# Group norm by image and quarter, images turned ahead of local attention, experts' weights turned on DVE, narrow tiles over whole blocks

**Trace summary.** One profiled execution on the slowest core, in us unless ns is written; L12 is line 12 of the kernel. 1 busy time (PEld: TensorE's weight loads), 2 busy tenths in 40 slices (PEclk: granted clock), 3 DMA queues, 4 the chain that ended last, 5 costly groups with the idle time before them and its releaser, 6 DMA issues.

```text
span 957.5 us, 24022 instructions
## 1 busy us (share of the span) xinstructions
PE 827.7 (86%) x8420; PEld 502.8 (53%) x8420; DVE 622.3 (65%) x1425; ACT 456.7 (48%) x894; POOL 409.4 (43%) x524
## 2 busy tenths in 40 slices
PE   4777899999999689969989868688979999999940
PEld 4546677777777556637778733222323333333430
DVE  0443787878788457744887865678647667666644
ACT  2042566666666434434545434444535555555520
POOL 0000455555555211100345556666666774444570
PEclk9975999999999789989998989989989999999985
DMA  7212000000006398000000041142142233222108
GB/s 197 58 53 75 14 8 11 8 11 8 11 8 109 126 339 268 3 2 2 14 19 19 21 72 27 34 69 47 32 68 53 50 60 48 40 47 34 20 3 263
DMA packets 156254, 56.29 MB, mean 59 GB/s; under 512 B 121103, under 2 KB 150617, under 8 KB 156176
## 3 DMA queue, kind: packets, MB, share of 16 engines
q1 hardware_dynamic: 142736, 45.69, 21.3%
q0 software_dynamic: 9088, 8.55, 2.7%
q10 hardware_dynamic: 4352, 1.05, 0.5%
HBM read 25.09 MB, written 28.51 MB: 56 GB/s over the span
## 4 chain that ended last, share of the span: by engine, by line
PE 30%; DMA 7%; POOL 6%; DVE 5%; issue 5%; ACT 1%; SPq 1%; ACTq 0%; POOLq 0%; DVEq 0%
PE bank L1351 17%; PE bank L1361 9%; DMA slot_x<-rows,slots 6%; POOL slot_x L1232 4%; PE bank L1369 2%; POOL chosen_out L1242 2%; DVE norm_T L1750 1%; ACT norm_T L1458 1%; DMA ex_gate_id<-slot_x 1%; PE bank L1291 1%; DVE residual L1770 1%; PE bank L1264 1%; SPq L1184 1%; DVE norm_T L1768 1%; DMA norm_T<-chosen_out 1%
## 5 line engine op out<-in xcount | busy, mean ns | idle before, releaser
L1351 PE MATMUL bank<-ex_xt,ex_w 64*114 64x512 f32 (+7 forms) x936 | 217.7, 589 | 28.1 <-DVE ex_xt L1695 13.8
L1750 DVE TENSOR_TENSOR norm_T<-norm_T,bank 114x512 f32<-114x512 f32 (+7 forms) x234 | 142.1, 630 | 101.4 <-ACT norm_T L1458 99.1
L1242 POOL DMA_INDIRECT chosen_out<-ex_out,ex_id x156 | 152.8, 979 | 119.0 <-DVE norm_T L1750 38.6
L1458 ACT ACTIVATE norm_T<-bank 114x512 f32<-114x512 f32 (+7 forms) x234 | 129.9, 558 | 95.6 <-PE bank L1351 94.5
L1232 POOL DMA_INDIRECT slot_x<-rows,slots x128 | 124.3, 971 | 110.4 <-issue 63.6
L1351 PEld LDWEIGHTS bank<-ex_xt,ex_w 64*114 64x114 f32 x936 | 76.8, 179 | 144.4 <-issue 109.0
L461 POOL TENSOR_TENSOR probs<-shifted,win_rden 128x512 f32<-128x512 f32 x64 | 66.7, 1043 | 104.6 <-DVE win_rden L655 98.0
L1361 PE MATMUL bank<-norm_T,ex_w 114*64 114x512 f32 (+7 forms) x468 | 100.2, 563 | 0.3 <-ACT ex_w L1445 0.3
L641 DVE TENSOR_REDUCE win_max<-ps_s 128x8 f32<-128x512 f32 x64 | 44.0, 687 | 36.7 <-PE ps_s L501 36.7
L1361 PEld LDWEIGHTS bank<-norm_T,ex_w 114*64 114x64 f32 x468 | 29.7, 136 | 67.1 <-issue 50.5
L1451 ACT ACTIVATE norm_T<-bank 128x512 f32<-128x512 f32 (+7 forms) x39 | 21.8, 559 | 78.2 <-PE bank L1361 78.2
(11 more groups left out here) (259 smaller groups left out, 1465.3 us busy)
## 6 DMA issues: line engine op xcount, KB each, us to landing
slot_x<-blank SPq DMA_DIRECT2D x1, 17028.0 KB, 56.4
ex_x<-slot_x SPq DMA_DIRECT2D x128, 64.0 KB
norm_T<-chosen_out SPq DMA_DIRECT2D x8, 512.0 KB, 7.0
w_in<-in_L_ffn_w_dram SPq DMA_DIRECT2D x24, 168.0 KB
chosen_out<-ex_out,ex_id POOLq DMA_INDIRECT x156, 2.2
wlocal_in<-in_L_conv_w_local_dram SPq DMA_DIRECT2D x2, 1152.0 KB, 7.2
norm_T<-in_x_dram SPq DMA_DIRECT2D x4, 512.0 KB, 8.8
staged<-norm_T SPq DMA_DIRECT2D x32, 64.0 KB, 1.8
```

The lines of the kernel that those rows point to most:

```text
L1242: eng.indirect_dma_start(s.chosen_out[:, :], bass.IndirectOffsetOnAxis(ex_id[k % OUTS][0:depth(k), j:j + 1].bitcast(U32), 0), out[k % OUTS ...
L1351: eng.matmul(ps[b][0:HCHUNK, 0:width(k)], w13[par][halves(i), c * HCHUNK:(c + 1) * HCHUNK], xt[par][halves(i), 0:width(k)], start=True, st ...
L1458: eng.activation(act[c % DEEP][:, 0:width(k)], ps_1[c % DEEP][0:HCHUNK, 0:width(k)], ACT.Silu).then_inc(act_n, 1)
L1750: eng.tensor_tensor(h[par][:, c, 0:width(k)], act[c % DEEP][:, 0:width(k)], ps_3[c % deep3(k)][0:HCHUNK, 0:width(k)], ALU.mult).then_inc(h ...
```

**Timings so far.**

| | us |
|---|---|
| median of 3 runs (lowest, highest) | 963.86 (961.8, 964.34) |
| the profiled execution | 959.29 |
| its span, first to last instruction | 957.5 |
| PE busy, share of the span | 827.7, 86% |
| DVE | 622.3, 65% |
| ACT | 456.7, 48% |
| GpSimd | 409.4, 43% |

**Reference program.**

```python
x = x + L0_conv(_gn(x), ...)                 # group norm: 32 groups of 2 channels over the whole image
#   q, k, v = 1x1 convolutions to 8 heads of 32; attention within 8x8 windows;
#   plus a 3x3 convolution of v (w_local, b_local); then w_out, b_out
t = to_tokens(x)
t = t + L1_attn(_ln(t), ...)                 # axial attention: 8 heads, images attend to images, gate, Wo, bo
t = t + L1_ffn(_ln(t), router_w, w1, w2, w3) # 8 experts of 682 units, top 2: silu(w1 x) * (w3 x), then w2
```

**Change tried.**

`constants`, `conv_weights` and `group_norm` become one block, `prologue`. x is loaded first, as (image, quarter of its rows) on the 128 partitions by 64 positions by channel, in two halves; q, k, v and out weights are loaded on ACT's queue. DVE takes bn_stats of each of the 32 groups in each half, combines them, and PE averages over the four partitions of an image with a block matrix, once for the mean, once for the spread. DVE finds the inverse root with 32 columns. DVE (20 groups) and ACT (12) write the normalized x twice, side by side, and PE turns it in eight steps of eight 128x128 transposes; ACT and DVE evict these in turn, straight to the place where local attention reads each image as four windows. Taps are now copied by ACT, and taps 7 and 8 stand between PE's turns.

In local attention the staging, the turn and the window copies are gone. The bodies of all images are written out. The bank of taps and output is double. GpSimd pads image n+1 ahead of normalizing n, in two operations instead of four. The experts' weights are loaded here by SP in rows of 32 columns, two experts ahead of the residual and axial loads and the others behind, and DVE turns them in 32x32 blocks after every odd image.

In the experts a chunk has 128 units and the last one 96 (zero beyond 682), instead of 114 each. Narrow tiles have the same widths but are cut in whole blocks of 128 slots and a rest, so they take 4, 3, 3, 2, 2, 1 and 1 pieces instead of 4 each, in scatter, transposes and the sums on DVE; their gates are loaded for all 512 slots.

```diff
+def prologue(nc, ctx, s, a, sem):
 ...
+        def of_group(g):
+            return x[:, :, 2 * g:2 * g + 2].unsqueeze(2).to_broadcast([P, 2 * LHALF, 2, 2])
+
+        def both_of_group(g):
+            return twofold.rearrange("p (l two c) -> p l two c", two=2, c=C)[:, :, :, 2 * g:2 * g + 2]
 ...
+        def home(step):
+            r, half = divmod(step, 2)
+            return s.xt[:, :].rearrange("p (b h q r c) -> p b h q r c", h=2, q=QUARTER, r=QUARTER, c=WIN)[:, :, half, :, r, :]
 ...
+                src = a["x"].rearrange("b (q r) c e -> (b q) (r c) e", q=QUARTER)
+                for h in range(2):
+                    some = slice(h * LHALF, (h + 1) * LHALF)
+                    eng.dma_start(x[:, some, :], src[:, some, :]).then_inc(x_in[h], 16)
 ...
+                def turn(step):
+                    if step == 0:
+                        eng.wait_ge(norm_a, BY_ACT)
+                        eng.wait_ge(norm_d, GROUPS_OF_CHANNELS - BY_ACT)
+                        eng.wait_ge(heads_kept, 2 * HEADS)
+                    if step >= 2:
+                        eng.wait_ge(out_a if step % 2 == 0 else out_d, step // 2)
+                    r, half = divmod(step, 2)
+                    for c in range(WIN):
+                        l = r * SIDE + half * WIN + c
+                        last = eng.transpose(psA[:, step % 2 * 2 + c // 4, c % 4 * P:(c % 4 + 1) * P], twofold[:, l * P:(l + 1) * P], s.ident[:, :])
+                    last.then_inc(turned_n, 1)
+
 ...
-                                              start=(k == 0), stop=(k == 1))
-                    last.then_inc(taps_done, 1)
+                eng.wait_ge(blocks_n, 1)
+                eng.wait_ge(sums_n, 1)
+                eng.matmul(psG[:, 0:GROUPS_OF_CHANNELS], part_mean[:, :], total[:, :], start=True, stop=True).then_inc(mean_n, 1)
+                tap(0)
+                eng.wait_ge(spread_n, 1)
+                eng.matmul(psG[:, GROUPS_OF_CHANNELS:2 * GROUPS_OF_CHANNELS], part_mean[:, :], var[:, :], start=True, stop=True).then_inc(var_n, 1)
+                for t in range(1, 7):
+                    tap(t)
+                turn(0)
+                turn(1)
+                tap(7)
+                turn(2)
+                turn(3)
+                tap(8)
 ...
+                def keep_tap(t):
+                    eng.wait_ge(taps_done, t + 1)
+                    eng.activation(tapT[:, t], psB[:, t % 2, 0:2 * P].rearrange("p (b e) -> p b e", b=2), ACT.Copy).then_inc(tap_free, 1)
 ...
+                def normalize(first, last):
+                    for g in range(first, last):
+                        eng.activation(both_of_group(g), of_group(g), ACT.Identity, scale=rstd[:, g:g + 1], bias=shift[:, g:g + 1]).then_inc(norm_a, 1)
 ...
+                def turn_out(step):
+                    eng.wait_ge(turned_n, step + 1)
+                    eng.activation(home(step), turned_bank(step), ACT.Copy).then_inc(out_a, 1)
 ...
+                keep_tap(0)
+                keep_tap(1)
+                eng.wait_ge(rstd_n, 1)
+                normalize(0, 2)
+                for t in range(2, 7):
+                    normalize(2 * t - 2, 2 * t)
+                    keep_tap(t)
+                turn_out(0)
+                keep_tap(7)
+                turn_out(2)
+                keep_tap(8)
+                turn_out(4)
+                turn_out(6)
 ...
+                for h in range(2):
+                    eng.wait_ge(x_in[h], 16)
+                    for g in range(GROUPS_OF_CHANNELS):
+                        mine.did(eng.bn_stats(stats[:, h, g, :], x[:, h * LHALF:(h + 1) * LHALF, 2 * g:2 * g + 2]))
+                mine.settle()
 ...
+                mine.then(eng.tensor_tensor(pairwise[:, 0, :, :], means[:, 0], means[:, 1], ALU.add))
+                eng.tensor_reduce(total[:, :], pairwise[:, 0, :, :], AX.X, ALU.add).then_inc(sums_n, 1)
+                eng.wait_ge(mean_n, 1)
 ...
+                for again in range(3):
+                    mine.then(eng.tensor_tensor(newt[:, :], rstd[:, :], rstd[:, :], ALU.mult))
+                    mine.then(eng.scalar_tensor_tensor(newt[:, :], newt[:, :], -0.5, var[:, :], ALU.mult, ALU.mult))
+                    mine.then(eng.scalar_tensor_tensor(rstd[:, :], newt[:, :], 1.5, rstd[:, :], ALU.add, ALU.mult))
+                eng.scalar_tensor_tensor(shift[:, :], mean[:, :], -1.0, rstd[:, :], ALU.mult, ALU.mult).then_inc(rstd_n, 1)
+                for g in range(BY_ACT, GROUPS_OF_CHANNELS):
+                    eng.tensor_scalar(both_of_group(g), of_group(g), mean[:, g:g + 1], rstd[:, g:g + 1], ALU.subtract, ALU.mult).then_inc(norm_d, 1)
+                for step in range(1, STEPS, 2):
 ...
+        def images(body):
+            for n in range(BATCH + 1):
+                body(n, n % 2)
 ...
+        def image(n):
+            return s.xt[:, n * L:(n + 1) * L]
 ...
+                    for m, name in enumerate(("w1", "w3")):
+                        w = a[f"L1_ffn_{name}"][e]
+                        for lane in range(2):
+                            every, rest = bands(2 * m + lane)
+                            columns = slice(lane * B32, (lane + 1) * B32)
+                            eng.dma_start(w13_rows[i][every, 0:ROW_BLOCKS - 1, :], w[0:whole, columns].rearrange("(b h) c -> h b c", h=B32)).then_inc(rows_in[i], 16)
+                            eng.dma_start(w13_rows[i][rest, ROW_BLOCKS - 1, :], w[whole:HID, columns]).then_inc(rows_in[i], 16)
+                    full = (HCHUNKS - 1) * HCHUNK
+                    w = a["L1_ffn_w2"][e]
 ...
+                load_rows(0)
+                load_rows(1)
 ...
+                for e in range(2, EXPERTS):
+                    load_rows(e)
 ...
+                def padded(n):
+                    inside = xp[n % 2][:, 0, 1:1 + SIDE, 1:1 + SIDE].rearrange("p r (h c) -> p r h c", h=2)
+                    squares = image(n).rearrange("p (h r c) -> p r h c", h=2, c=WIN)
 ...
+                def turn_rows(k):
+                    e, second = divmod(k, 2)
+                    i = e % 2
+                    if second == 0:
+                        eng.wait_ge(rows_in[i], 16 * ROW_LOADS * (e // 2 + 1))
+                        eng.transpose(s.w13[:, e, :], w13_rows[i][:, :, :].rearrange("p b c -> p (b c)")).then_inc(rows_turned, 1)
+                    else:
+                        eng.transpose(s.w2[:, e, :, :].rearrange("p k c -> p (k c)"),
+                                      w2_rows[i][:, :, :, :].rearrange("p k l c -> p (k l c)")).then_inc(rows_turned, 1)
+
 ...
+                    if there(n) and n % 2 == 1:
+                        turn_rows(n // 2)
 
 ...
-HPAD = HCHUNK * HCHUNKS
+HCHUNK, HCHUNKS = 128, 6
+REST = 96
+HPAD = (HCHUNKS - 1) * HCHUNK + REST
 ...
+        def units(c):
+            return min(HCHUNK, HPAD - c * HCHUNK)
 ...
-            return R * depth(k)
+            return SLOT if sym(k) or k < 2 * TOK // SLOT else SLOT - (k + 1 - 2 * TOK // SLOT) * SLOT // EXPERTS
 ...
+        def blocks(k):
+
+            return -(-width(k) // P)
+
+        def rows_of(k, j):
+
+            return min(P, width(k) - j * P)
 ...
                 def scatter(k):
                     eng.wait_ge(oc_n, k + 1)
-                    for j in range(R):
+                    for j in range(blocks(k)):
 ...
-                        eng.indirect_dma_start(s.chosen_out[:, :], bass.IndirectOffsetOnAxis(ex_id[k % OUTS][0:depth(k), j:j + 1].bitcast(U32), 0),
-                                               out[k % OUTS][0:depth(k), j, :], None, bounds_check=2 * TOK - 1, oob_is_err=False).then_inc(added[k % OUTS], 16)
+                        some = slice(0, rows_of(k, j))
+                        eng.indirect_dma_start(s.chosen_out[:, :], bass.IndirectOffsetOnAxis(ex_id[k % OUTS][some, j:j + 1].bitcast(U32), 0),
```

497 lines of the change are left out of this document (192 added, 305 removed).

**After the run.** The kernel now needs 7.6% less time.

| | us |
|---|---|
| kernel before, median of 4 runs (lowest, highest) | 962.83 (960.84, 964.34) |
| changed kernel, median of 4 runs | 888.69 (887.44, 893.1) |
| ratio, 95% interval | 0.9239 [0.9202, 0.9277] |
| profiled execution and its span, changed kernel | 889.28, 887.4 |

What follows compares the result with a forecast made beforehand. Bounds: PE in local attention, a DVE/ACT/PE chain in GroupNorm, GpSimd's scatters at the end. Savings of 56 us by local attention's end plus 11.7 in the experts, 67.7, give 891.6 from the profiled run, 896.2 for the median; range 884 to 918.

Steps and rivals of the forecast that it cites:

- Prologue: Start of the kernel, one stage for three: local attention starts at 52 us instead of 89.2, bounds 44 and 76.
- the clock allowance: Prologue: PE half idle from 10 to 32 us, so turns can run at the lower clock; 4 us added, 9 for all.
- 31 periods: 15.3 us less: Local attention: without PE's turn each image takes 6.38 us instead of 6.88, over 31 periods.
- The head: Start of local attention: the first right side can start at once, 2.9 us in, 4.5 us less.
- DVE's transposes: Local attention: expert-weight transposes of 0.90 and 0.57 us after odd images fit DVE's slack; 1 us taken, bounds 0 and 11.
- Loads of the rows: Local attention: SP's expert-weight loads, 3.3 us an expert against 25.5, cost nothing; only the first is tight, up to 3 us.
- Experts: Last stage: 16 scatters for 28 save 9.7 us, narrower transposes, sum and product about 2; together 11.7, bounds 9 and 14.
- Late prologue: Rival: the prologue's unknown operations at their upper bounds, ending at 76 us; 24 us more, 920 us; chance 0.16.
- DVE pacing: Rival: DVE paces local attention, every transpose added in full, 11.8 us less the 1 taken; 907 us; chance 0.08.
- Unrolled code: Rival: written-out images cost a 1.32 us wait each for 28 images, 37 us; 933 us; chance 0.04.
- Loads, as a pace of the stage: Rival: experts' weight loads pace local attention, at 36 us an expert 75 us more; 971 us, slower; chance 0.03.
- an end that doesn't shorten: Rival: the last scatters' landing, not their number, releases the reload; only 2 of 11.7 us come; 906 us; chance 0.03.

Runs made afterwards that it cites:

- the repeat: The changed kernel itself measured once more, unedited, for a second trace: 889.4 us, local attention 215.7 us against 216.1 in the first trace.
- idle transposes: Changed kernel plus unused identity transposes on PE where it waits at the prologue's end and in the first image: 887.47 us, again 886.14; two further kernels add edits.

**Why the prediction was right, and where not.**

The prediction, 896 us between 884 and 918, holds the 888.69. The chances named faster with 0.96. Of the 7.5 us between forecast and result, 5.2 are in its last step. It added 4.6 us because the median of three executions lay that far above the profiled one; of the changed kernel the median lies 0.6 below its profiled one, and in the later sets of the kernel before the medians were 959.3 to 961.0, close to the 959.29 profiled. The rest is in the span, 887.4 for 889.8, and it is a sum of larger errors of both signs: prologue 7.5 less than forecast, local attention 3.0 more, axial scores 0.7 less, routing 2.6 more. That the span came so near is partly luck.

- **Prologue: the mechanism right, two terms too dear.** 52 forecast, 44.5 measured. x lands at 6.6 (6.3). The statistics took 8.2 us, not 10.9: 0.128 us each, below the lower bound of 0.15. The chain to the root took 6.6 (6.3). Normalizing 7.1 to the last of ACT (8.1), turning to 38.15 (9.5 for 10), products and end 6.4 (6.7). Together 3.8 us less. The other 3.7 are the clock allowance, and this step failed: it charged for turns at the lower level, and turning and tap products ran at the higher one, 1.00 from 28.6 to 44.5 us. PE was slow earlier, in its first taps, where only the two small matmuls of the mean and the spread are on x's chain. The prediction's reading of the earlier trace rows, "granted 1.00 through 34.4 us", was wrong: the clock's record of the kernel before begins at 20.6 us, and the tap products of L172 take 0.42 us each (median) up to 19 us and 0.275 behind that. The Trainium skill (TensorE: Matmul & The Clock Gate, Part 1) calls the throttled state the default, and these durations agree with it. What the prediction said would follow by that page, slow first taps beside DVE's statistics and an unchanged sum, is what came.
- **Local attention: right for the steady image, wrong for its count and edges.** The period of 6.38 was met to 0.01. The step "31 periods: 15.3 us less" gave 12.2 (213.1 to 201.0). By the runs: 28 x 0.44 = 12.3 for the turn, 1.7 for the loop, which the sum hadn't, and 1.9 lost in the first two images (7.7 and 8.2 us, against 7.2 and 6.8 in the old kernel without its loop). That loss is the clock again, at the place where the prediction had no term: 4 us of price stood in the prologue, and 3.9 us of cost came from the first right side to the third scores, 4.8 in the repeat. The idle transposes show that it is the clock and not the latency of the first images: with them these parts fall to the same length in all four traces. The head was 2.5 us (2.9). The end, 12.9 us for 11.7, is no error of the prediction's: it is 11.6 in the repeat and in six other traces with the same end.
- **DVE's transposes: right.** 0.86 and 0.53 us (0.90, 0.57), cost nothing where 1 was taken; done twice they cost 3.8. Slack that "is just enough", with 6.25 of 6.38 us, was the right reading.
- **Loads of the rows: right, with little to spare.** The first transpose, at 63.4 us, waits for no load, with 128 B packets. By the Trainium skill (DMA: Bandwidth & Descriptors, Specifications) they are four times too small; nothing in the changed kernel waited for them, as the prediction weighed it. Only the first is tight, it said, up to 3 us: in the four kernels with idle transposes, where that transpose is due some 3 us sooner, DVE waits 0.6 to 1.2 us for it, and PE's period is 0.4 to 1.0 longer once.
- **Experts: right for the gap, 2 us by luck.** 11.7 forecast, 11.6 measured (373.6 to 362.0), 2.7 in the stage and 8.9 in the gap (9.7 forecast). Undone and done alone the gap is 8.9 and 9.1 us of trace, and the narrower transposes and sums are 0.8 us both times, where the sum had 2. The other 2.0 of the 2.7 lie in the 32 full tiles ahead (310.2 us to 308.2, from the first one's transpose to the last one's), where the repeat shows 309.7. What caused them wasn't tried. In the steady part the tile period is 8.88 us before and after, so chunks of 128 changed nothing there.
- **Rivals.** Late prologue: no term went to its upper bound. DVE pacing: refuted at one transpose, true at two. Unrolled code: no piece of the kind in local attention; the loop cost 1.7 us, the other way round. The argument against it was wrong, though: PE did have such a piece in another unrolled stretch of the kernel before, 1.6 us in its axial scores. Loads, as a pace of the stage, and an end that doesn't shorten: refuted.

```profile
PE ax_ps_a L879 <- issue: 2.6, 3, 1.6
```

- **Not in the sum**: routing 2.6 us longer. In the trace nearly all of it comes between 119 and 125 us into the stage, behind 10 us with 0.50 to 0.53 granted where it was 0.77 to 0.89 before. Its instructions are the same but for small fills on GpSimd. Even so, chance alone isn't shown: three traces of old kernels have 133.2 to 133.6 us, and of eleven with the change one has 133.0 and ten have 134.6 to 139.9. How the change would lengthen it wasn't tried.

**What to carry to other kernels.**

Price a step on the bounding engine by its neighbours' starts in the steady state, and count the periods in which it stands at that rate; the edges of a pipeline are a term of their own. Before moving work under an engine's slack, read the slack after the heaviest case (here 0.0 us of idle time, and still free); doubling the work shows how near the next bound is. One trace is one execution: before a stage's length is explained, look at a second trace of the same kernel (here the end of local attention, 12.9 and 11.6 us). A few us won in one stage drown in the spread of the others, 602 to 612 us here: read the stage for the mechanism, and the total over many executions, side by side, for the gain.
